# Top-2 mixtures with eight token tiles in place of twelve through all experts, and 24 in place of 20 stored and sorted

**Trace summary.** How to read it: one execution, slowest core, us unless ns; L and a number is a source line. 1 busy time by engine, 2 the same in 40 slices (tenths; PEclk the granted TensorE clock), 3 DMA queues, 4 the chain that set the end, 5 groups by cost and what they waited for, 6 DMA issues and landing times. The chain is left out here.

```text
span 3807.2 us, 83916 instructions
## 1 busy us (share of the span) xinstructions
PE 3253.0 (85%) x23994; PEld 2540.8 (67%) x23994; DVE 2332.2 (61%) x6725; ACT 1928.4 (51%) x5270; POOL 1423.1 (37%) x2114
## 2 busy tenths in 40 slices
PE   6999999999997966999999795688888848559877
PEld 5888888888886754777777574355555536438756
DVE  5666666666665456666666545278888635576544
ACT  4666666666664533555555442366666623333223
POOL 2222222222222452444444254055555304236334
PEclk9999999999998988999999897899999969789978
DMA  8300000000001220000000121000111122100012
GB/s 136 49 1 5 4 1 5 4 1 5 4 1 35 62 61 10 3 3 4 3 3 8 35 67 56 7 30 27 38 32 32 24 49 61 41 1 12 12 41 80
DMA packets 150298, 100.12 MB, mean 26 GB/s; under 512 B 28240, under 2 KB 140128, under 8 KB 149920
## 3 DMA queue, kind: packets, MB, share of 16 engines
q1 hardware_dynamic: 139296, 77.24, 9.1%
q0 software_dynamic: 10112, 20.84, 1.7%
q10 hardware_dynamic: 768, 0.53, 0.1%
HBM read 39.53 MB, written 37.52 MB: 20 GB/s over the span
## 5 line engine op out<-in xcount | busy, mean ns | idle before, releaser
L352 POOL TENSOR_TENSOR aa_prob<-aa_prob,aa_inv 128x128 f32<-128x128 f32 (+1 forms) x512 | 288.2, 584 | 817.2 <-DVE aa_inv L569 800.8
L665 POOL TENSOR_TENSOR ab_prob<-ab_prob,ab_inv 128x128 f32<-128x128 f32 (+1 forms) x512 | 248.2, 506 | 353.8 <-DVE ab_inv L821 353.8
L375 PE MATMUL aa_proj<-aa_xs,aa_w 128*128 128x256 f32 x1280 | 355.4, 392 | 12.4 <-DMA aa_w<-in_L_attn_a_W_qkv 11.0
L484 ACT ACTIVATE aa_qkv<-aa_proj 128x512 f32<-128x512 f32 x384 | 229.4, 597 | 249.8 <-PE aa_proj L375 196.0
L789 ACT ACTIVATE ab_prob<-ab_ps_score,ab_low 128x128 f32<-128x128 f32 (+1 forms) x512 | 210.2, 418 | 185.5 <-DVE ab_low L815 183.7
L1897 POOL TENSOR_TENSOR lm_sq<-lm_comp 128x512 f32<-128x512 f32 x128 | 161.2, 1259 | 252.7 <-DVE lm_comp L2063 240.5
L271 PE MATMUL n_turned<-ident,XN 128*128 128x128 f32 x256 | 55.1, 366 | 228.3 <-DVE XN L253 228.2
L375 PEld LDWEIGHTS aa_proj<-aa_xs,aa_w 128*128 128x128 f32 x1280 | 213.8, 191 | 44.7 <-issue 12.5
L501 ACT ACTIVATE aa_prob<-aa_minus,aa_low 128x128 f32<-128x128 f32 (+1 forms) x512 | 225.4, 444 | 0.9 <-DVE aa_low L561 0.9
L2052 DVE TENSOR_REDUCE lm_low<-lm_ps_score 128x2 f32<-128x512 f32 x256 | 164.4, 684 | 94.9 <-PE lm_ps_score L1943 94.9
L495 ACT ACTIVATE aa_th_su<-aa_look_su 128x384 f32<-128x384 f32 x256 | 125.7, 491 | 188.7 <-PE aa_look_su L419 188.7
(11 more groups left out here) (548 smaller groups left out, 9185.9 us busy)
## 6 DMA issues: line engine op xcount, KB each, us to landing
rt_pairs<-rt_empty SPq DMA_DIRECT2D x2, 4615.0 KB, 43.6
lm_feat<-la_qk SPq DMA_DIRECT2D x64, 128.0 KB
rt_slots<-rt_empty SPq DMA_DIRECT2D x2, 2515.5 KB, 44.6
lm_staged<-la_stack SPq DMA_DIRECT2D x32, 128.0 KB, 2.2
lm_feat<-la_qk SPq DMA_DIRECT2D x256, 8.0 KB
XN<-rt_back SPq DMA_DIRECT2D x8, 512.0 KB, 5.8
aa_w<-in_L_attn_a_W_qkv SPq DMA_DIRECT2D x8, 384.0 KB
fa_xin<-rt_back SPq DMA_DIRECT2D x8, 320.0 KB, 5.7
```

The source lines that it names most:

```text
L352: ins = nc.gpsimd.tensor_tensor(prob[:, h, a:b], prob[:, h, a:b], inv[:, h, t:t + 1].broadcast_to([P, b - a]), ALU.mult)
L375: ins = nc.tensor.matmul(proj[:, i * SEQ:(i + 1) * SEQ], w[:, m, :], xs[:, k, :], start=True, stop=True)
L484: nc.scalar.activation(qkv[:, k, j, :, :].rearrange("p a b -> p (a b)"), proj[:], ACT.Copy, scale=SCALE if j == 0 else 1.0).then_inc(kept, 1)
L665: ins = nc.gpsimd.tensor_tensor(prob[:, h, a:b], prob[:, h, a:b], inv[:, h, t:t + 1].broadcast_to([P, b - a]), ALU.mult)
```

**Starting point.**

| | before |
|---|---|
| time, median of 3 runs (lowest to highest) | 3811.66 us (3809.21 to 3812.41) |
| the profiled execution: time / span | 3809.58 us / 3807.2 us |
| PE busy | 3253.0 us (85%) |
| DVE busy | 2332.2 us (61%) |
| ACT busy | 1928.4 us (51%) |
| POOL busy | 1423.1 us (37%) |
| mean granted TensorE clock | 0.936 of full speed |

**Reference program.**

```python
def _L0_ffn_ref(x, Wg, bg, W1, b1, W2, b2, gamma, beta):   # E = 8 experts, d = 128, f = 256
    logits = jnp.einsum('bsd,de->bse', x, Wg) + bg
    topk_vals, topk_idx = jax.lax.top_k(logits, 2)
    topk_w = jax.nn.softmax(topk_vals, axis=-1)
    h = jax.nn.relu(jnp.einsum('bsd,edf->bsef', x, W1) + b1)
    eo = jnp.einsum('bsef,efd->bsed', h, W2) + b2
    sel = jnp.take_along_axis(eo, topk_idx[..., None], axis=2)
    mixed = jnp.sum(sel * topk_w[..., None], axis=2)
    y = mixed + x
    mu = jnp.mean(y, axis=-1, keepdims=True)
    var = jnp.mean(jnp.square(y - mu), axis=-1, keepdims=True)
    return gamma * (y - mu) * jax.lax.rsqrt(var + LN_EPS) + beta
...
    x = x + _L0_attn_a_ref(_layernorm(x), ...)
    x = x + _L0_ffn_ref(_layernorm(x), ...)
    x = x + _L0_attn_b_ref(_layernorm(x), ...)
    x = x + _L0_ffn_ref(_layernorm(x), ...)
    ...
```

**Patch.** DENSE goes from 12 to 8. Everything else in the function follows from this constant: SENT from 20 to 24, UNITS from 24 to 16, GROUPS from 3 to 2, ROUTED from 47 to 55, the last of the three loaded parts from 27 to 35 sorted tiles, each of the four fetches from 5 to 6 tiles, and the last unit in WHEN from 25 to 18.

```diff
     E, F = EXPERTS, 256
     CHUNKS = TOK // 512
-    DENSE = 12
+    DENSE = 8
     SENT = TILES - DENSE
     UNITS = DENSE // 4 * E
```

**Predicted.** GpSimd's sending was taken to become the limit on the start of the sorted tiles. Per mixture -8.7 us (start) + 10.4 (returns) + 2.7 (tail) = +4.4 us, +9 us in all: 3821 us, range 3813 to 3829.

**After the run.** The edit hardly moved the run time (+0.38%).

| | before | after |
|---|---|---|
| time, median (lowest to highest) | 3812.03 us (3807.76 to 3814.15), 6 runs | 3825.44 us (3824.09 to 3828.02), 6 runs |
| ratio to before, 95% interval | | 1.0038 (1.0025 to 1.0050), slower by 13.4 us |
| the profiled execution: span | 3807.2 us | 3821.6 us |
| PE busy | 3253.0 us | 3222.3 us |
| POOL busy | 1423.1 us | 1456.5 us |

TensorE has 31 us less work and GpSimd 33 us more. The first mixture after, in POOL's timeline, answers to the earlier trace rows: the last send, the first sorted part, the first return.

The account below looks back on a forecast made before the run.

Parts of the forecast that it names:

- The mechanism: In each mixture, sending becomes the limit after the change, so sorted tiles start only 8.5 to 9 us earlier.
- this slack: Before the change, sorted rows are there at 1313.9 but TensorE takes them at 1333.0: about 19 us.
- The price of 10.3 us for eight sends: GpSimd's 8 added stores per mixture at 1.27 us each, 0.97 busy and 0.30 between.
- The routed stage: Sorted tiles and their returns: 8 more tiles at 1.30 us each add 10.4 us per mixture.
- The tail: Last return to last pair addition: fetching 24 tiles in place of 20 adds 2.7 us per mixture.
- the sum: Forecast for one mixture: -8.7 + 10.4 + 2.7 = +4.4 us; +9 us for both.
- The way to the other side: Per mixture, fill 2 us better, pace and tail 3 us better, giving 3810 us; chance of faster 0.07.
- The fill: Start of the routed stage: on the way to 3810 us, filling faster from idle gains 2 us per mixture.

**Why the prediction was right.**

Forecast was a slower kernel, 3821 us with a range of 3813 to 3829 us; measured were 3825.44 us, +13.4 us where +9 us were forecast. The mechanism was right, and two sizes fell short. The kernel is slower because each mixture starts its sorted tiles only 8.6 us earlier, although the dense stage ends 30.9 us earlier, and then pays 12.2 us for eight more returns, 2.4 us for the larger fetch and 1.0 us at its end.

- **Main cause: the stores to DRAM (the sends) take the dense stage's place as the limit.** The prediction said that the stored rows are there about 19 us before TensorE takes them, that removing 28 us of dense work uses up this slack, and that eight more sends then leave the start only 8.5 to 9 us ahead of before. The first return came 8.3 and 9.0 us earlier, counted from the first send, although the dense stage ended 30.9 us earlier (28 us were forecast, which makes no difference once the sends end last). With 8 of the 24 dense units of each mixture removed alone the first return came 19.0 and 18.4 us earlier and the two mixtures took 37.4 us less (the whole program, which also varies outside them, 3771.19 us against 3814.16 us); with 8 sends added alone the time did not move (ratio 1.0004, 0.9994 to 1.0013); with both, the sends took back 22.6 us of the 37.4. The price of 10.3 us for eight sends held in the mean: the time from the first to the last send grew by 11.6 us in the first mixture and by 9.1 us in the second, unequal because the one long send in each sequence went from 4.43 to 5.74 us in the first and from 6.00 to 4.95 us in the second.
- **The routed stage: right in kind, mis-sized.** The term was 8 tiles at the old pace of 1.30 us from one return to the next, 10.4 us for each mixture. Eight more sorted tiles alone measured 10.65 us in the returns (3836.05 us in all, +21.9 us). In the changed kernel the returns take 12.2 us longer, at a pace of 1.33 us. The step that failed is to carry the old pace over: with the short dense stage, the 48 sends and the 55 tiles together the pace was 1.32 us in the mean of the two mixtures, where each of these by itself, and the first two together, left it at 1.30 to 1.31 us. GpSimd's waits for VectorE's result tiles, beyond the 0.30 us that lie between any two of its DMAs, add up to 0.7 and 0.8 us among the returns before and to 2.8 and 2.7 us after. One delay is known: the fifth result tile waits for the first return to land while a larger load runs, and the fifth return comes 1.1 us later behind the fourth than before in the first mixture and 0.2 us later in the second. For the small delays that make up the rest no cause was found.
- **The tail: right in size.** 2.7 us were forecast for the fetch of 24 tiles and the larger additions; from the last return to the last tile's statistics 2.4 us were measured in both mixtures.
- **Left out: the end of the block.** From the last tile's statistics to the next block the kernel waited 5.53 us before and 6.50 us after, 1.0 us for each mixture, which the sum did not have.
- **The way to the other side** was a faster fill from an idle start and returns that hide more. The fill, from the first sorted tile to the first return, was 1.0 us shorter in one mixture and 0.9 us longer in the other, and the returns hid nothing more. TensorE idled 20.45 us and then ran the first sorted tiles at a granted clock of 0.50 (1.2 GHz); but before the change the same tiles ran at 0.50 too, after 0.83 us of idle time, and TensorE did not leave that clock sooner (0.87 in the window from 1339 us). The Trainium skill ("TensorE: Matmul & The Clock Gate", section "What's actually happening") says that the throttled state is the default and that activity releases it; the trace agrees, with 0.50 at the restart and 1.00 from 1330 us on, and shows that here it costs nothing new.

By steps, for both mixtures: the start -17.3 us, the returns +24.4 us, the tail +4.8 us, the block ends +1.9 us, together +13.8 us of the 14.4 us between the spans.

**What to carry to other kernels.**

Where two paths meet, removing work from the one that ends last is worth only the other's slack, and work moved onto that other path uses up the same slack: measure both ends (here 1313.9 us for the stored rows, 1333.0 us for the dense stage) before a constant that trades one against the other is moved. A tile that leaves the dense stage cost four DMAs of 1.27 to 1.30 us on GpSimd, two to store its rows and two to return its results, against 7.7 us of dense stage (30.9 us for four tiles). By these numbers the trade pays while the dense stage still ends last by more than the added stores take, and once the stores end last a tile less in the dense stage saves nothing and costs all four DMAs; that is an estimate, as no other number of dense tiles was run. The removal, the sends and the sorted tiles together made the two stretches 9.1 us longer, where the runs with fewer changes add up to 8.2 us; by whole-program medians it was +9.0 us against -1.1 us, and the rest of the program differed by up to 7.5 us between profiles. So compare such parts in a stretch cut from the trace.

**What the runs showed of the hardware.**

**The end of a block grew with the number of GpSimd's DMAs.** VectorE's timeline at the first operation behind the first mixture, before the change (87 indirect DMAs in the mixture) and after it (103):

```profile
1423.29 0.22 DVE L206 TENSOR_TENSOR fa_work<-fa_st 128x32 f32<-128x32 f32 x1 [5.52 <-PEq L925]
```

```profile
1430.91 0.21 DVE L206 TENSOR_TENSOR fa_work<-fa_st 128x32 f32<-128x32 f32 x1 [6.51 <-PEq L925]
```

With 87 such DMAs the wait was 5.5 us in both kernels that had them; with 95 it was 6.2 us, whether the eight added ones were sends or returns, and with one or the other number of dense units; with 103 it was 6.5 us in the changed kernel and 6.8 us in the other, so the number is not all that counts. No engine shows work in it. What it is made of was not tried.

**Some returns land late.** The returns land in a median of 2.2 to 2.3 us in every kernel; the longest took 4.0 us before, 4.3 us after, and 4.9 and 5.2 us in the kernel with 16 units, 48 sends and 55 tiles, where the load of 35 sorted tiles runs beside the first returns. Whether that load is the cause was not tried, and it is not the only one: before the change the last result tile waited 0.61 us for a return to land, more than 70 us after the loads were in, and in the second mixture of the changed kernel, with the load running, the longest landing was 3.1 us. The Trainium skill ("DMA: Bandwidth & Descriptors", section "Anatomy of one DMA — SWDGE (gpsimd) path") fits a DMA's time as about 2.0 us and its bytes over 436 GB/s; for the 64 KB of a return that makes an estimate of 2.15 us, which the median agrees with and the longest ones do not.

**TensorE and GpSimd both come close to the pace of the returns.** The landing time does not set it. GpSimd needs 0.97 us busy and 0.30 us between two returns, 1.27 us for 128 rows, in every kernel; the pace is 1.30 us and more. TensorE is busy nearly all the time meanwhile, at the full clock, before and after the change (columns as above):

```profile
1341.00:1398.00 57.00, 56.84 (x390) 50.02 (x388) 32.75 (x87) 25.91 (x85) 42.79 (x47) 1.00 0.16 52
```

```profile
1333.00:1402.00 69.00, 67.90 (x462) 59.18 (x461) 38.78 (x103) 30.33 (x101) 50.23 (x54) 1.00 0.21 65
```

So a sorted tile costs TensorE about as much as its return costs GpSimd. After the change TensorE is without work in 1.10 of 69.00 us, so faster returns alone could gain about 1.6% of the pace, 0.02 us a tile; this is an estimate, as no run separates the two.

**One store in each sequence is long.** Near the start of each sequence of 40 or 48 stores one takes 4.4 to 6.2 us in place of 0.97 us, in every kernel. In all 14 sequences it ends 0.8 us after a run of VectorE additions without a pause between them, the ones that add the first dense units. From the first mixture before the change:

```profile
1256.70 6.38 DVE L1228 SCALAR_TENSOR_TENSOR XN<-fa_ring,fa_gate,XN 128x128 f32<-128x128 f32 x24
1259.50 4.43 POOL L963 DMA_INDIRECT rt_pairs<-fa_xr,fa_slot  x1 [0.30 <-issue]
```

The stores just ahead of it, beside the same additions, took 0.97 and 0.98 us. No run tried the cause.
